# The last sums of a routed ViT block: four tiles each on two engines, the part that needs no load moved ahead, and a token's two rows kept in a slot of three

## The diff under test

Four things are changed at the end of the program.

1. `BY_PE` is now tiles 1, 3, 5, 7 and `BY_DVE` tiles 0, 2, 4, 6, four each. The fourth sum of PE lies in `bank[1]`, and `weight_diagonals` runs in step 15 as well.
2. The identity-times-h matmuls of the four tiles stand ahead of the matmuls without use and wait for nothing that is loaded. The matmuls without use are 32 in place of 38.
3. SP loads 96 partitions of every tile, in the order 0 to 7, and ACT's one load brings partitions 96 to 99 of all eight. `wait_back` waits for `back_rest` with every tile.
4. `yt` has three rows for each token (`APART`), of which two are used: the scatter writes to rows 3n and 3n + 1, and the loads read 2 KB out of every 3 KB, where they read 2 KB out of every 2 KB.

```diff
+APART = 3
 NOWHERE = 4.0 * TOKENS
 BY_ACT = TILES - 2
-BY_PE = (1, 6, 7)
-BY_DVE = (0, 2, 3, 4, 5)
-LOADS = (0, 1, 2, 6, 3, 7, 4, 5)
+BY_PE = (1, 3, 5, 7)
+BY_DVE = (0, 2, 4, 6)
 EVEN = 96
-FIRST = 2
-LAST_WARM = 38
+LAST_WARM = 32
...
         def wait_back(engine, t):
             engine.wait_ge(back_in[t], 16)
-            if t >= FIRST:
-                engine.wait_ge(back_rest, 16)
-
-        by_token = yt.rearrange("(t p i) d -> p t i d", t=TILES, i=2)
+            engine.wait_ge(back_rest, 16)
+
+        by_token = yt.rearrange("(t p i) d -> p t i d", t=TILES, i=APART)[:, :, 0:2, :]
 
         def sum_ps(n):
-            return (bank[2], bank[3], score_ps[:, 3, :])[n][0:TT, 0:DIM]
+            return (bank[2], bank[3], score_ps[:, 3, :], bank[1])[n][0:TT, 0:DIM]
...
-            for t in LOADS:
-                rows = slice(0, TT if t < FIRST else EVEN)
-                sp.dma_start(back[rows, t, :, :], by_token[rows, t, :, :]).then_inc(back_in[t], 16)
+            for t in range(TILES):
+                sp.dma_start(back[0:EVEN, t, :, :], by_token[0:EVEN, t, :, :]).then_inc(back_in[t], 16)
...
-                    bounds_check=2 * TOKENS - 1, oob_is_err=False).then_inc(y_out[n % YBUF], 16)
+                    bounds_check=APART * TOKENS - 1, oob_is_err=False).then_inc(y_out[n % YBUF], 16)
...
-            act.dma_start(back[EVEN:TT, FIRST:TILES, :, :], by_token[EVEN:TT, FIRST:TILES, :, :]).then_inc(back_rest, 16)
+            act.dma_start(back[EVEN:TT, :, :, :], by_token[EVEN:TT, :, :, :]).then_inc(back_rest, 16)
...
+            for n, t in enumerate(BY_PE):
+                nc.tensor.matmul(sum_ps(n), ident[0:TT, 0:TT], h[:, t, :], start=True, stop=False, skip_group_check=True)
             keep_busy(bank[0], LAST_WARM)
             pe.wait_ge(diag_ready, 2 * len(BY_PE))
             for n, t in enumerate(BY_PE):
                 wait_back(pe, t)
-                nc.tensor.matmul(sum_ps(n), ident[0:TT, 0:TT], h[:, t, :], start=True, stop=False)
-                nc.tensor.matmul(sum_ps(n), diag[:, 2 * n, :], back[:, t, 0, :], start=False, stop=False)
-                nc.tensor.matmul(sum_ps(n), diag[:, 2 * n + 1, :], back[:, t, 1, :], start=False, stop=True).then_inc(sum_done, 1)
+                nc.tensor.matmul(sum_ps(n), diag[:, 2 * n, :], back[:, t, 0, :], start=False, stop=False, skip_group_check=True)
+                nc.tensor.matmul(sum_ps(n), diag[:, 2 * n + 1, :], back[:, t, 1, :], start=False, stop=True,
+                                 skip_group_check=True).then_inc(sum_done, 1)
...
-    c_target = np.stack([2 * token, 2 * token + 1], axis=1)
+    c_target = np.stack([APART * token, APART * token + 1], axis=1)
...
-    yt = nc.dram_tensor("yt", (2 * TOKENS, DIM), F32).ap()
+    yt = nc.dram_tensor("yt", (APART * TOKENS, DIM), F32).ap()
```

## The computation

```python
def reference(x, cls_tok, ...):
    h = tok(x, W)                                        # patches @ W, class token in front: 16 x 50 x 256
    h = h + attn(layernorm(h), Wq, bq, Wk, bk, Wv, bv, Wo, bo)
    h = h + moe(layernorm(h))
    return h

def moe(x, ...):
    shared = silu(x @ ws_gate) * (x @ ws_up) @ ws_down
    scores = sigmoid(x @ gate_w.T)
    topk_w, topk_idx = top_k(scores, 2)
    topk_w = 2.5 * topk_w / (topk_w.sum(-1) + 1e-20)
    route = zeros((T, 16)).at[arange(T)[:, None], topk_idx].set(topk_w)
    eo = silu(x @ w_gate[e]) * (x @ w_up[e]) @ w_down[e]  # for each expert e
    return einsum('te,eth->th', route, eo) + shared
```

## Baseline

| | before |
|---|---|
| median of 3 runs | 173.84 us (173.74 to 174.68) |
| the profiled execution | 174.83 us |
| its span, first to last instruction | 172.8 us |
| mean granted TensorE clock | 0.99 of 2.4 GHz |
| last matmul of the expert steps ends | about 152.4 us |
| last scatter into `yt` has landed, loads start | 156.7 to 156.8 us |
| first of the last sums starts (DVE) | 162.77 us |
| last store to `out` is started | 170.31 us |

### Its profile

The page is one execution under the profiler, slowest core; times in us unless marked ns, Lnnn a source line. Parts: engine busy times, 40 slices in busy tenths (PEclk is TensorE's granted clock), DMA queues, the critical chain, the costliest instruction groups (busy, mean ns, idle before and its releaser), DMA issues.

```text
span 172.8 us, 3992 instructions
## 1 busy us (share of the span) xinstructions
PE 157.8 (91%) x1337; PEld 116.0 (67%) x1340; DVE 103.8 (60%) x307; ACT 67.2 (39%) x183; POOL 78.4 (45%) x110
## 2 busy tenths in 40 slices
PE   7999999988989899999888987979999999999193
PEld 2777767655757577877765645969998888744061
DVE  6355368977989869886566353667744434420271
ACT  2001013634765577767352512423437455300001
POOL 8032336508774112565787730164666556570000
PEclk9999999999999999999999999999999999999969
DMA  5998999994799799996222328353555410003953
GB/s 149 379 389 217 431 424 423 423 426 123 320 426 423 232 330 412 406 394 223 75 73 75 105 63 232 103 152 112 157 169 153 139 29 0 4 0 77 220 163 109
DMA packets 16334, 37.86 MB, mean 219 GB/s; under 512 B 3722, under 2 KB 11434, under 8 KB 14908
## 3 DMA queue, kind: packets, MB, share of 16 engines
q1 hardware_dynamic: 12392, 24.04, 41.4%
q10 hardware_dynamic: 1556, 10.28, 14.8%
q0 software_dynamic: 2368, 3.30, 6.2%
HBM read 16.94 MB, written 21.00 MB: 220 GB/s over the span
## 4 chain that ended last, share of the span: by engine, by line
PE 74%; DVE 12%; DMA 5%; issue 4%; ACT 2%; POOL 1%; SPq 0%; POOLq 0%; ACTq 0%
PE bank L910 10%; PE bank L1184 8%; PE score_ps L1208 7%; PE bank L1188 6%; PE bank L1014 4%; PE bank L1041 4%; DMA vbd<-yt 4%; PE bank L1172 4%; PE bank L997 4%; PE bank L897 3%; DVE qr L673 3%; PE score_ps L977 2%; PE bank L1062 2%; PE score_ps L920 2%; PE bank L920 2%
## 5 line engine op out<-in xcount | busy, mean ns | idle before, releaser
L449 POOL DMA_INDIRECT yt<-qT,goal x28 | 27.3, 973 | 27.1 <-issue 13.6
L910 PE MATMUL bank<-weights,xp 128*100 128x256 f32 x96 | 21.7, 379 | 0.0
L383 POOL TENSOR_SCALAR ve<-mv 100x1 f32<-100x1 f32 x16 | 4.5, 279 | 33.9 <-DVE mv L649 33.8
L910 PEld LDWEIGHTS bank<-weights,xp 128*100 128x100 f32 x96 | 15.6, 167 | 4.7 <-issue 0.2
L1184 PE MATMUL bank<-xp,wexp 128*128 128x128 f32 x128 | 17.0, 276 | 0.2 <-ACT xp L598 0.2
L1208 PE MATMUL score_ps<-wexp,qs 128*128 128x256 f32 (+1 forms) x56 | 16.8, 384 | 0.0
L598 ACT COPY xp<-bank 128x256 f32<-128x256 f32 x28 | 10.3, 371 | 14.4 <-PE bank L1172 14.4
L1184 PEld LDWEIGHTS bank<-xp,wexp 128*128 128x128 f32 x128 | 15.5, 192 | 0.5 <-ACT xp L598 0.5
L897 PE MATMUL bank<-warm 128*128 128x512 bf16 x55 | 14.0, 410 | 1.6 <-DVE warm L658 1.2
L605 ACT ACTIVATE qb<-bank 128x128 f32<-128x128 f32 x28 | 7.8, 277 | 15.1 <-PE bank L1184 8.8
L1188 PE MATMUL bank<-wexp,xp 128*128 x48 | 12.3, 380 | 0.0
(11 more groups left out here) (144 smaller groups left out, 329.8 us busy)
## 6 DMA issues: line engine op xcount, KB each, us to landing
xg<-wexp ACTq DMA_DIRECT2D x1, 8995.0 KB, 25.4
xg<-wexp SPq DMA_DIRECT2D x1, 5397.0 KB, 15.1
wexp<-w_experts SPq DMA_DIRECT2D x2, 1920.0 KB, 10.3
kM<-xg SPq DMA_DIRECT2D x28, 128.5 KB, 2.2
wexp<-w_experts SPq DMA_DIRECT2D x1, 2304.0 KB, 11.7
xp<-x_patches SPq DMA_DIRECT2D x7, 300.0 KB, 6.7
vbd<-yt SPq DMA_DIRECT2D x6, 192.0 KB, 7.6
vbd<-early SPq DMA_DIRECT2D x8, 106.2 KB
```

Source lines behind the costliest of these rows:

```text
L449: nc.gpsimd.indirect_dma_start(out=yt[:, :], out_offset=bass.IndirectOffsetOnAxis(ap=goal[:, n:n + 1], axis=0), in_=yrows[:, n % YBUF, :], ...
L910: last = nc.tensor.matmul(bank[t % 2][0:TT, 0:DIM], xp[:, t, k * TT:(k + 1) * TT], wp[:, k, :], start=(k == 0), stop=(k == KP - 1))
```

## Timing with the edit

New time over old: 0.9939, so faster.

| | before | after |
|---|---|---|
| median (20 runs each, same chip) | 174.44 us | 173.48 us |
| ratio | | 0.9939, 95% interval 0.9917 to 0.9961 |
| the profiled execution | 174.83 us | 172.81 us |
| its span | 172.8 us | 170.8 us |
| start of the loads to the end of the span | 16.0 us | 13.5 us |

A ratio leaves out the runs that are more than 1.5% above the fastest of their kernel; the medians are of all runs.

What follows compares the result with a forecast made beforehand. The prediction held the end bound by the yt loads and by PE, idle then at the lower clock. Even loads 1.1 us plus sums 1.3 us made 2.4: 173.84 - 2.4 = 171.4 us, range 169.2 to 173.0.

Steps and rivals of the forecast that it cites:

- 1.3 us for the sums: After the last load: four sums each and h's products ahead cut 5.4 us to 4.1, at the full clock.
- the full 2.4: Whole end of the kernel: 1.1 us from even loads plus 1.3 us from sums, taken off the 173.84 us median.
- The loads, 1.1 us: Loads of yt: with 96 partitions each, the last lands at 166.3 us in place of 167.4, 1.1 us earlier.
- the 90 that I kept: Start of the loads: the first 2.25 us still run at 90 GB/s and bring 202 kB by 159.25 us.
- the 224: Loads after 159.25 us: the other 1,436 kB flow at 224 GB/s to the end, 6.4 us.
- one of my own signs of being wrong: Loads in full flow: the forecast is wrong if their rate moves from about 224 GB/s.
- no such stretch would be left: End of the loads: DMA share stays near 1.0 until the last load is in, with no stretch at 0.65.
- The share of 0.55: Start of the loads, before 159.25 us: a DMA share of 0.55 agrees with ten of 16 engines for 100 partitions.
- ACT's load: priced at nothing: Wait for back_rest with every tile: the load lands at 162.8 us, between 161 and 164.8, and costs nothing.
- The spacing: Reads of yt with rows three apart: no effect, the rate stays at 224 GB/s.
- The first and the last rival: Loads of yt: spaced rows read faster, 169.0 to 169.8 us, chance 0.26; or slower, 175.0 us, chance 0.07.
- The rival of the lower clock: PE's last products: idling lowers the clock, costing 0.9 us, or back_rest lands late; about 172.4 us, chance 0.14.

Runs made afterwards that it cites:

- before, second profile: The kernel before, unchanged, run against itself for a second profile; ratio 1.0066 (1.0023 to 1.0110), 12 runs.
- before, filled: The kernel before with 52 matmuls without use in place of 38; ratio to the kernel before 1.0016 (0.9983 to 1.0049).
- before, unfilled: The kernel before with 8 matmuls without use in place of 38; ratio to the kernel before 1.010 (1.0058 to 1.0143).
- sums alone: The kernel before with four sums each on PE and DVE, h's products ahead, 32 matmuls without use, loads 0 to 7 still uneven; ratio to before 0.9994.
- sums alone, filled: The kernel with only the sums changed, with 44 matmuls without use in place of 32; ratio to the kernel before 1.001 (0.997 to 1.0049).
- even loads alone: The kernel before with 96 partitions in every SP load, ACT loading partitions 96 to 99 of all tiles, every tile waiting for both; ratio to before 0.989.
- even loads alone, filled: The kernel before with only the loads made even, and 48 matmuls without use in place of 38; ratio to the kernel before 0.9954 (0.9918 to 0.9990).
- after, again: The changed kernel, unchanged, run and profiled once more beside the kernel before; ratio to the kernel before 0.9946 (0.9909 to 0.9982).
- after, filled: The changed kernel with 40 matmuls without use in place of 32; ratio to the kernel before 0.9955 (0.9912 to 0.9998).
- after, rows two apart: The changed kernel with APART back at 2 in place of 3; ratio to the kernel before 0.9956 (0.9924 to 0.9988).
- small load by POOL: The changed kernel with ACT's load split into four that POOL starts, each for two tiles with its own semaphore; median 171.75 us, ratio to before 0.989.
- small load by POOL, rows two apart: The changed kernel with ACT's load split into four started by POOL, and APART 2 in place of 3; median 171.79 us, ratio to before 0.9878.

## Afterwards

### Why the prediction was wrong, point by point

All profiles of the end, in one table (times in us; the clock is that in PE's sums):

| kernel | loads from | last landing behind that | from there to the end | tail | clock |
|---|---|---|---|---|---|
| before, first profile | 156.8 | 10.6 | 5.4 | 16.0 | 0.50 for 3.4 us |
| before, second profile | 157.6 | 10.3 | 4.3 | 14.7 | 1.00 |
| before, filled | 158.0 | 10.1 | 4.4 | 14.5 | 1.00 |
| before, unfilled | 157.1 | 10.1 | 5.9 | 16.0 | 0.50 |
| sums alone | 157.0 | 9.9 | 5.1 | 15.0 | 0.50 for 3.4 us |
| sums alone, filled | 156.8 | 10.3 | 4.5 | 14.7 | 1.00 |
| even loads alone | 157.6 | 9.2 | 4.5 | 13.7 | 1.00 |
| even loads alone, filled | 158.2 | 9.4 | 4.5 | 13.9 | 1.00 |
| after | 157.3 | 9.1 | 4.3 | 13.5 | 1.00 |
| after, again | 158.0 | 9.3 | 4.4 | 13.7 | 1.00 |
| after, filled | 156.8 | 9.0 | 4.4 | 13.45 | 1.00 |
| after, rows two apart | 156.9 | 9.1 | 4.5 | 13.6 | 1.00 |
| small load by POOL | 157.3 | 8.1 | 4.5 | 12.5 | 1.00 |
| small load by POOL, rows two apart | 156.9 | 8.3 | 4.1 | 12.4 | 1.00 |

- **The term that failed: 1.3 us for the sums.** It set 5.4 us from the last landing to the end before against 4.1 after. The 4.1 was nearly right (4.3 to 4.4 measured). The 5.4 belonged to the one execution that was profiled, whose clock fell on PE's last products; with the clock at 1.00 the kernel before takes 4.3 to 4.4 us there. The split of the tiles and the products ahead then have next to nothing to shorten: with the clock held up they gave 0.2 us the wrong way behind uneven loads, and at most 0.4 the right way behind even ones. What I read as the price of PE's nine products was mostly the price of the clock, and the earlier trace rows had it in plain sight.
- **The step behind it: the difference against one execution, taken off the median.** The dear profile stood 0.99 us above the median, the text said so, and then took the full 2.4 off the median all the same. A term that rests on a stretch at the lower clock should have been weighed by how often that stretch is there. The median itself was low as well: three runs gave 173.84, twenty gave 174.44, which is 0.6 of the 2.1 us by which 171.4 missed.
- **The loads, 1.1 us: right in size, by a working that was not.** The last landing came 0.8 to 1.5 us earlier behind the loads' start (9.1 and 9.3 after; 10.1, 10.3 and 10.6 before), and the even loads alone give the whole gain. But the first 2.25 us brought 167 GB/s and not the 90 that I kept, and the rest did not keep the 224: in full flow it was 280, and 268 to 295 in all kernels with even loads and ACT's one small load. That the rate of the loads moves was one of my own signs of being wrong; it was not the spacing that moved it (290 with the rows two apart) but the even loads. And the share fell to 0.54 at the end, where I had said that no such stretch would be left: 1,573 of the 1,638 kB had been begun by 164.98, the last packet of a load ended at 165.96, and the landing came 0.46 us behind that, where I had allowed 0.6. The share of 0.55 that I set against ten of 16 engines (0.63) was a loose fit; the ten late times of a load of 100 partitions ("What the small load costs") say it better.
- **ACT's load: priced at nothing, and it was the dearest thing left.** The text took the wait on it as hidden. Tile 0 was in at 162.3, close to the 162.8 of the text, and ACT's load before it, at 161.8 (4.5 us behind the loads' start), so nothing waited longer for that; but with the load taken off ACT the last landing moved by 1.0 us. The rule cited from the Trainium skill ("DMA: Bandwidth & Descriptors", section "Why a DMA increments its semaphore by 16 and not by 1"), by which a load whose slowest dimension is 4 runs on four engines, fits this: the last four of 16 times are late as long as ACT makes that load. I counted its rows against all rows of the busiest engine (62 to 56) and found a tenth, when the question was what those four engines still had to do after the others were done. The experiment changed the starting engine, the split and the semaphores that the sums wait for together. That the late four are gone is shown; whether four loads started by ACT would have done the same is open.
- **The spacing: right.** No effect, at either rate of the loads. The first and the last rival fall with it.
- **The rival of the lower clock** had the right mechanism in the wrong kernel. In the changed kernel PE idles 1.5 and 1.6 us ahead of its first sum, and the clock stays at 1.00 in both profiles; it was the kernel before that paid, in one of its two.

Why even the faster of these loads flow at 268 to 295 GB/s with all engines busy, when rows of the same size flowed at 375 in the earlier trace rows, stays open, and so does why uneven loads flow more slowly while all engines are busy: it was not the spacing, and no run here separates the other candidates.

### What to carry to other kernels

Before a difference is taken from a profile, see whether the profiled execution is one like the others: a stretch at the lower clock near the end of the chain can be in one execution and not in the next, and then it belongs in the spread and not in the sum. When several transfers feed the last step, ask which engines are still moving bytes when most have finished; a small load on few of them, as ACT's 64 KB seem to be confined to four, can set the end for all. Hold a suspected cost fixed (here the clock, by matmuls without use) before a part is judged on its own.

### What was not expected of the hardware

- The same program set against itself came out at 1.0066 with an interval that leaves out 1. The start of the loads lies between 156.8 and 158.2 us in the profiles of the table, and at 156.8 and 157.6 in the two of one program; that alone is nearly as large as the effect of the change.
- Moving 64 KB of loads from ACT to POOL made the first tile's load, started by SP at the same time as before, land 2.5 us behind its start in place of 5.0.
- In two profiles of one program PE idled 3.3 and 3.45 us at the same place, and in one of them the clock fell behind it and in the other it did not: the earlier trace rows and the stretches of the second profile. In the kernel with the sums alone PE idled only 2.3 us, and the clock fell 1.5 us after it had started again.
